# One block of the weighting by C moves from VectorE to GpSimd in a selective-scan kernel

## The chip, the cores and the metric

The kernel runs on one core of a Trainium2 chip. The metric is the device time of one execution in microseconds (us), the median of several runs.

## The reference, cut to what matters

Two layers of a model are computed on 2048 tokens of width 512: a state-space scan, a feed-forward layer with Hadamard transforms, a gated mixer, and a mixture of 64 experts, each behind a layer norm and added to the residual. The change acts in the scan, which has 16 states for each of 512 channels:

```
dA  = exp(einsum('bld,dn->bldn', delta, A))
dBx = einsum('bld,bln->bldn', delta * x, Bm)
def step(h, inp):
    dA_t, dBx_t, C_t = inp
    h = dA_t * h + dBx_t
    y_t = einsum('bdn,bn->bd', h, C_t)      # the weighting by C
    return (h, y_t)
```

## The kernel before

The tokens go through in four chunks of 512 (c = 0 to 3); the 512 channels are four blocks of 128 partitions. For each chunk and each of the 16 states n, VectorE multiplies u by a broadcast of B (`bx`), runs four scans in place in `bx`, one for each block, and multiplies all four blocks by a broadcast of C into `hc`; GpSimd then adds `hc` to `y`. TensorE makes both broadcasts as matmuls into a PSUM bank each (`PB`, `PC`), and ScalarE makes the decays. In the gaps (`side`) the feed-forward layer and the mixer of earlier chunks run on the same engines. In some states the bank of C is lent for other work (`borrowed_c`): then C is broadcast late in the state, after the bank has come back. Each engine works through its list in order and waits on semaphores of the others.

Of the kernel before, what the change touches and what calls it, by code (L numbers as in the profile page):

```python
# [13 lines left out]
P = 128  # L14
CH = 512
NCH = T // CH
TT = CH // P
KT = D // P
NS = 16
# [35 lines left out]
def build(nc, a):  # L55
# [5 lines left out]
    ALU, ACT, AX = mybir.AluOpType, mybir.ActivationFunctionType, mybir.AxisListType  # L61
    ds = bass.ds
    top = ExitStack()
    sem = lambda n: top.enter_context(nc.semaphore(n))

    def wait(eng, s, v):

        if not (isinstance(v, int) and v <= 0):
            eng.wait_ge(s, v)

    def sb(ctx, name, shape, dt=fp32):
        return ctx.enter_context(nc.sbuf_tensor(name, shape, dt))
# [30 lines left out]
    with top:  # L103
# [20 lines left out]
        with A:  # L124
# [26 lines left out]
            dtr = sb(A, "dtr", [R, CH])[:, :]  # L151
            xdr = [sb(A, f"xdr{i}", [P, CH], f32r) for i in range(2)]
            th = sb(A, "th", [P, 2, CH])
            one = sb(A, "one", [P, 1])
            minus_one = sb(A, "minus_one", [P, 1])

# [64 lines left out]
            S_fm = sem("fold_mm"); S_mh = sem("mixer_hi"); S_fl = sem("fold_lo"); S_wl = sem("plain_lo")  # L221
            S_ms = [sem("mixer_stored0"), sem("mixer_stored1")]
            S_ring = [sem(f"ring_in{i}") for i in range(RING)]; S_dk = sem("down_block_used")
            S_an = sem("decay_rates"); S_cs = sem("scales_ready"); S_st0 = sem("state_zeroed")
            S_xd = sem("xdbl_mm"); S_hi = sem("xdbl_hi"); S_h2 = sem("xdbl_split"); S_dt = sem("dt_mm")
            S_abs = sem("sp_abs"); S_exp = sem("sp_exp"); S_ln = sem("sp_ln"); S_rel = sem("sp_relu")
            S_sp = sem("sp_corrected"); S_ro = sem("sp_one_added"); S_rs = sem("sp_rounded"); S_co = sem("sp_rest"); S_dl = sem("delta_ready"); S_u = sem("u_ready"); S_yi = sem("y_init")
            S_bb = sem("b_bcast"); S_cb = sem("c_bcast"); S_dA = sem("dA_ready"); S_bm = sem("bx_made")
            S_sc = sem("scanned"); S_sv = sem("state_saved"); S_cm = sem("h_weighted"); S_ya = sem("y_added")
            S_yT = sem("y_transposed"); S_x1 = sem("x1_made")  # L230
            S_g = sem("gate_mm"); S_up = sem("up_mm"); S_th = sem("tanh_done"); S_hg = sem("half_gated")
            S_gt = sem("gated"); S_ah = sem("gated_hi"); S_al = sem("gated_lo")
            S_dm = sem("down_mm"); S_de = sem("down_added"); S_x3 = sem("x3_stored")
            S_fill = sem("slots_filled"); S_sm = sem("routing_constants"); S_bt = sem("triangle_ready")
            S_lg = sem("logits_mm"); S_r = sem("route_step"); S_ex = sem("route_exp"); S_pm = sem("place_mm")
            S_sct = [sem(f"rows_out{i}") for i in range(SLOTS)]
            S_xe = [sem(f"rows_in{i}") for i in range(DEEP)]
# [106 lines left out]
            with nc.Block() as block:  # L344
# [219 lines left out]
                def _(pe):  # L564
# [116 lines left out]
                    def bcast_c(c, n):  # L681
                        for slot in range(2):
                            if (c, n, slot) in borrowed_c:
                                pe.wait_ge(*returned(*borrowed_c[c, n, slot]))
                        wait(pe, S_cm, NS * c + n)
                        nc.tensor.matmul(PC[:, :], sel[:, NS + n:NS + n + 1].to_broadcast([P, P]), xdr[c % 2][:, :],  # L686
                                         start=True, stop=True).then_inc(S_cb, 1)

# [16 lines left out]
                    def borrowed(c, n, slot):  # L705

                        for b, lent in ((PC, borrowed_c), (PB, borrowed_b)):
                            if (c, n, slot) not in lent:
                                continue
                            what, of, i = lent[c, n, slot]  # L710
                            if (c, n, slot - 1) in lent:
                                pe.wait_ge(*returned(*lent[c, n, slot - 1]))
                            if b is PC:
                                wait(pe, S_cm, NS * c + n)
                            else:
                                pe.wait_ge(S_bm, NS * c + n + 1)
                            if what == "yT":
                                y_transposes(of, i, b)
                            elif what == "ffn_T":
                                transposes(n2, TT * of + i, i, b, spr[:, i, :])  # L720
                            elif what == "mixer_T":
                                transposes(n3, TT * of + i, i, b, spr[:, i, :])
                            elif what == "scan_T":
                                transposes(n1, TT * of + i, i, b, spr[:, i, :])
                            elif what == "xdbl":
                                xdbl(of, b)
                            else:
                                dt(of, i, b)
# [160 lines left out]
                def _(act):  # L889
# [81 lines left out]
                    def decay(c, n, k):  # L971
                        i = KT * (NS * c + n) + k
                        act.wait_ge(S_dl, c + 1)
                        wait(act, S_sc, i - 1)
                        nc.scalar.activation(dA[k % 2][:, :], dl[c % 2][:, k, :], ACT.Exp, scale=an[:, k, n:n + 1]).then_inc(S_dA, 1)  # L975
# [17 lines left out]
                    def normed(n, c, t, dst):  # L993
                        act.wait_ge(n.nb, c + 1)
                        nc.scalar.activation(dst, xall[:, c, t, :], ACT.Identity, bias=n.nbt[:, t:t + 1],
                                             scale=n.rst[:, t:t + 1]).then_inc(n.xn, 1)

                    def norms(c, n, m):

                        if c >= 1:  # L1000
                            if (n, m) == (1, 3):
                                for t in range(TT):
                                    normed(n2, c - 1, t, spr[:, t, :])
                            if (n, m) == (14, 1):
                                for t in range(TT):
                                    normed(n3, c - 1, t, spr[:, t, :])
                        if c + 1 < NCH and (n, m) in ((4, 3), (5, 2)):
                            for t in ((0, 1) if n == 4 else (2, 3)):
                                wait(act, n2.tp, TT * c)
                                wait(act, n1.tp, TT * (c + 1) + t - 1 if n == 5 else 0)  # L1010
                                normed(n1, c + 1, t, spr[:, t, :])
# [29 lines left out]
                    def states(c):  # L1041
                        for n in range(NS):
                            i = NS * c + n
                            side(state_at(c, n, 0))
                            decay(c, n, 2)
                            decay(c, n, 3)
                            norms(c, n, 0)
                            borrowed(c, n, 0)
                            side(state_at(c, n, 1))
# [6 lines left out]
                                softplus_ln(c + 1)  # L1056
                            side(state_at(c, n, 2))
                            norms(c, n, 2)
                            act.wait_ge(S_sc, KT * (i + 1))
                            nc.scalar.activation(state[:, :, n:n + 1], bx[:, :, CH - 1:CH], ACT.Copy).then_inc(S_sv, 1)  # L1060
                            if n + 1 < NS:
# [90 lines left out]
                def _(dve):  # L1152
# [163 lines left out]
                    def states(c):  # L1316
                        for n in range(NS):
                            i = NS * c + n
                            dve.wait_ge(S_bb, i + 1)
                            wait(dve, S_sv, i)  # L1320
                            wait(dve, S_cm, i)
                            dve.wait_ge(S_u, c + 1)
                            nc.vector.tensor_tensor(bx[:, :, :], u[:, :, :], PB[:, :].unsqueeze(1).to_broadcast([P, KT, CH]),  # L1323
                                                    ALU.mult).then_inc(S_bm, 1)
# [19 lines left out]
                            if n + 1 == NS and c + 1 < NCH:  # L1344
                                dve.wait_ge(S_bm, i + 1)
                                delta_x(c + 1)
                            dve.wait_ge(S_cb, i + 1)
                            dve.wait_ge(S_sc, KT * (i + 1))
                            wait(dve, S_ya, i)
                            nc.vector.tensor_tensor(hc[:, :, :], bx[:, :, :], PC[:, :].unsqueeze(1).to_broadcast([P, KT, CH]),  # L1350
                                                    ALU.mult).then_inc(S_cm, 1)
                            side(state_at(c, n, 3))
                            norms(c, n, 3)
# [52 lines left out]
                        dve.wait_ge(n4.bn, i + 1)  # L1406
                        nc.vector.bn_aggr(n4.mvt[:, i % TT, :], n4.st6[:, i % TT, :]).then_inc(n4.mv, 1)

                    nc.vector.memset(state[:, :, :], 0.0).then_inc(S_st0, 1)
                    nc.vector.memset(eps[:, :], EPS)  # L1410
                    nc.vector.memset(one[:, :], 1.0)
                    nc.vector.memset(minus_one[:, :], -1.0)
# [10 lines left out]
                    dve.wait_ge(S_cs, 3)  # L1423
                    nc.vector.tensor_scalar(cs[:, 0:M0], cs[:, 0:M0], 0.5 / (D * F0 ** 0.5), None, ALU.mult).then_inc(S_cs, 1)
                    nc.vector.tensor_scalar(cs[:, M0:M2], cs[:, M0:M2], 0.5, None, ALU.mult).then_inc(S_cs, 1)
                    dve.wait_ge(S_st0, 1)
                    first_head()
                    for c in range(NCH):
                        states(c)
                    for pos in range(DRAIN, TAIL):  # L1430
                        side(pos)
                        if pos == DRAIN + 11:
                            dve.wait_ge(S_sm, 16 * 4)
                            nc.vector.memset(ones[:, :], 1.0)
                            nc.vector.memset(chosen_sum[:, :], 0.0)
                            nc.vector.tensor_copy(before[:, :], before_f[:, :]).then_inc(S_bt, 1)
                        for c, t in mixer_T_in_drain:
                            if (c, t) == (3, 0) and pos == TURN + 2:
                                mixer_stats(c)
# [71 lines left out]
                def _(pool):  # L1511
                    def add(c, n):
                        i = NS * c + n
                        pool.wait_ge(S_cm, i + 1)
                        wait(pool, S_ya, i)
                        if n == 0:
                            pool.wait_ge(S_yi, c + 1)
                        nc.gpsimd.tensor_tensor(y[c % 2][:, :, :], y[c % 2][:, :, :], hc[:, :, :], ALU.add).then_inc(S_ya, 1)  # L1518

                    def gated_lo(h, j):  # L1520
                        i = first_pair[h] + j
# [47 lines left out]

                    def states(c):  # L1570
                        for n in range(NS):
                            for m in range(4):
                                side(state_at(c, n, m))
                                if state_at(c, n, m) - 1 in plain_at:
                                    plain_lo(plain_at[state_at(c, n, m) - 1])
                                if c >= 1 and (n, m) == (1, 2):
# [131 lines left out]
```

## Time and profile before

| what | value |
|---|---|
| time, median of 3 runs | 1709.13 us (1702.77 to 1710.74) |
| the profiled execution | 1722.31 us, span 1720.5 us |
| TensorE (PE) busy | 1505.0 us, 87% |
| VectorE (DVE) busy | 1049.3 us, 61% |
| ScalarE (ACT) busy | 587.0 us, 34% |
| GpSimd (POOL) busy | 784.6 us, 46% |
| weighting by C on DVE | 64 x 2.28 us |

The busy shares are averages over stages that differ: the scan ends near 1010 us of the span, and the rest, up to the end, is routing, the mixer's tail and the experts, in which VectorE has little to do. What the change is worth has to be read in the stretch where chunks one to three are scanned, and by which engine the others wait for there.

### The profile page before, as it was taken

How to read it: one execution, taken by the hardware profiler on the slowest of the kernel's cores; microseconds unless marked ns; L12 is line 12 of the kernel's file. 1: busy time of each engine (PE TensorE's matmuls, PEld its weight loads, DVE VectorE, ACT ScalarE, POOL GpSimd, SP SyncE). 2: the span in 40 equal slices, each digit the busy share in tenths (PEclk: the TensorE clock that was granted, in tenths of full speed). 3: DMA queues.
4: the chain of work that ended last, by engine and by line, in shares of the span. 5: the costliest groups of instructions: out<-in, count | busy, mean ns of one | idle time of the engine just before them, and what ended most of it. 6: DMA issues, size and time to landing. Idle time of an engine off the chain costs nothing. (4 is left out here: it accounts for less than half of the span.)

```text
span 1720.5 us, 18848 instructions
## 1 busy us (share of the span) xinstructions
PE 1505.0 (87%) x5792; PEld 1038.6 (60%) x5792; DVE 1049.3 (61%) x1535; ACT 587.0 (34%) x1050; POOL 784.6 (46%) x483
## 2 busy tenths in 40 slices
PE   6989966899857999888999989999985699999990
PEld 2444323577645777776787878888874355555550
DVE  4887679798789887889888865452454122222220
ACT  4444633343534244534333332121321133233220
POOL 3467854253744345634445434773257322222232
PEclk8999987999978999999999999999997799999995
DMA  6899764256663666667565557998761599999997
GB/s 205 247 281 266 213 199 163 73 157 190 202 180 126 187 205 213 188 202 268 154 186 186 173 166 248 369 370 256 241 211 54 174 327 324 321 317 311 305 252 135
DMA packets 193539, 380.39 MB, mean 221 GB/s; under 512 B 20994, under 2 KB 95106, under 8 KB 192944
## 3 DMA queue, kind: packets, MB, share of 16 engines
q1 hardware_dynamic: 165360, 322.89, 59.7%
q0 software_dynamic: 20032, 39.92, 9.8%
q10 hardware_dynamic: 8064, 16.55, 2.8%
q8 instruction: 42, 0.69, 0.2%
q14 instruction: 41, 0.34, 0.1%
HBM read 301.65 MB, written 124.35 MB: 248 GB/s over the span
## 5 line engine op out<-in xcount | busy, mean ns | idle before, releaser
L1518 POOL TENSOR_TENSOR y<-y,hc 128x2048 f32<-128x2048 f32 x64 | 293.1, 4579 | 255.5 <-DVE hc L1350 255.5
L598 PE MATMUL bank<-tokT,ring 128*128 128x512 f32 x768 | 309.1, 402 | 13.9 <-DVE xall L1202 7.2
L1332 DVE TENSOR_TENSOR_SCAN bx<-bank,state,bx 128x512 f32<-128x512 f32 x256 | 312.7, 1267 | 0.8
L600 PE MATMUL bank<-tokT,ring 128*128 128x512 f32 x768 | 303.7, 395 | 0.0
L599 PE MATMUL bank<-tokT,ring 128*128 128x512 f32 x768 | 303.4, 395 | 0.0
L975 ACT ACTIVATE bank<-dl,an 128x512 f32<-128x512 f32 x256 | 171.0, 684 | 330.6 <-DVE bx L1332 330.5
L1524 POOL TENSOR_TENSOR act<-th,act 128x512 fp32r<-128x512 f32 x88 | 116.0, 1318 | 260.3 <-ACT act L899 259.7
L854 PE MATMUL bank<-wgu,xeT 128*128 128x384 f32 x512 | 178.5, 492 | 5.9 <-DMA wde<-wd_in 4.5
L598 PEld LDWEIGHTS bank<-tokT,ring 128*128 128x128 f32 x768 | 146.8, 191 | 50.6 <-issue 17.6
L600 PEld LDWEIGHTS bank<-tokT,ring 128*128 128x128 f32 x768 | 146.7, 191 | 32.4
L610 PE MATMUL bank<-ring,act 128*128 128x512 f32 x352 | 143.7, 408 | 24.7 <-DVE th L1182 19.4
L599 PEld LDWEIGHTS bank<-tokT,ring 128*128 128x128 f32 x768 | 146.8, 191 | 29.8
L1350 DVE TENSOR_TENSOR hc<-bx,bank 128x2048 f32<-128x2048 f32 x64 | 146.0, 2282 | 26.2 <-PE bank L686 25.6
L1323 DVE TENSOR_TENSOR bx<-u,bank 128x2048 f32<-128x2048 f32 x64 | 146.0, 2281 | 11.9 <-PE bank L678 8.8
L1600 POOL DMA_INDIRECT slots<-row,idx x128 | 127.0, 992 | 53.9 <-issue 41.4
L612 PE MATMUL bank<-ring,act 128*128 128x512 f32 x352 | 140.6, 399 | 0.0
L611 PE MATMUL bank<-ring,act 128*128 128x512 f32 x352 | 140.5, 399 | 0.0
L1175 DVE SCALAR_TENSOR_TENSOR th<-th,bank 128x512 f32<-128x512 f32 x96 | 65.7, 684 | 111.9 <-ACT th L894 96.7
L854 PEld LDWEIGHTS bank<-wgu,xeT 128*128 128x128 f32 x512 | 93.1, 192 | 60.4 <-issue 6.7
L1652 POOL DMA_INDIRECT acc<-ye,tok x32 | 49.3, 1541 | 163.6 <-DMA acc<-ye,tok 129.6
L871 PE MATMUL bank<-wde,hT 96*128 96x512 f32 x256 | 120.6, 593 | 0.5 <-DVE hT L1500 0.5
L1490 DVE SCALAR_TENSOR_TENSOR te<-te,bank 128x192 f32<-128x192 f32 x64 | 22.7, 354 | 154.0 <-ACT te L1123 154.0
(151 smaller groups left out, 2106.3 us busy)
## 6 DMA issues: line engine op xcount, KB each, us to landing
ring<-w_all SPq DMA_DIRECT2D x286, 512.0 KB
wgu<-wgu_in SPq DMA_DIRECT2D x64, 768.0 KB
wde<-wd_in SPq DMA_DIRECT2D x64, 384.0 KB
slots<-empty_in SPq DMA_DIRECT2D x16, 1154.0 KB, 8.8
w_all<-staged_u SPq DMA_DIRECT2D x64, 256.0 KB, 3.1
xe<-slots ACTq DMA_DIRECT2D x56, 288.5 KB
w_all<-fst SPq DMA_DIRECT2D x48, 256.0 KB, 3.8
w_all<-staged_d SPq DMA_DIRECT2D x32, 256.0 KB, 3.8
```

What stands on the lines that cost most here:

```text
L598: nc.tensor.matmul(b[:, :], w[:, k, 0, :], x[:, 0, k, :], start=(k == 0), stop=False)
L599: nc.tensor.matmul(b[:, :], w[:, k, 0, :], x[:, 1, k, :], start=False, stop=False)
L600: last = nc.tensor.matmul(b[:, :], w[:, k, 1, :], x[:, 0, k, :], start=False, stop=(k == KT - 1))
L610: nc.tensor.matmul(PF[t][:, :], act8[:, 0, j, tok], w[:, 0, :], start=(j == 0), stop=False)
L611: nc.tensor.matmul(PF[t][:, :], act8[:, 0, j, tok], w[:, 1, :], start=False, stop=False)
L612: last = nc.tensor.matmul(PF[t][:, :], act8[:, 1, j, tok], w[:, 0, :], start=False, stop=(j == pairs - 1))
L854: last = nc.tensor.matmul(CG[i % 2][:, 0:2 * FE], xeT[:, i % 2, k, :], wgu[i][:, k, :], start=(k == 0), stop=(k == KT - 1))
L975: nc.scalar.activation(dA[k % 2][:, :], dl[c % 2][:, k, :], ACT.Exp, scale=an[:, k, n:n + 1]).then_inc(S_dA, 1)
L1323: nc.vector.tensor_tensor(bx[:, :, :], u[:, :, :], PB[:, :].unsqueeze(1).to_broadcast([P, KT, CH]), ALU.mult).then_inc(S_bm, 1)
L1332: nc.vector.tensor_tensor_scan(bx[:, k, :], dA[k % 2][:, :], bx[:, k, :], state[:, k, n:n + 1], ALU.mult, ALU.add).then_inc(S_sc, 1)
L1350: nc.vector.tensor_tensor(hc[:, :, :], bx[:, :, :], PC[:, :].unsqueeze(1).to_broadcast([P, KT, CH]), ALU.mult).then_inc(S_cm, 1)
L1518: nc.gpsimd.tensor_tensor(y[c % 2][:, :, :], y[c % 2][:, :, :], hc[:, :, :], ALU.add).then_inc(S_ya, 1)
```

## The change

In chunks one to three ScalarE copies the broadcast of C from `PC` into SBUF (`pc`). GpSimd multiplies the first block of `bx` by that copy, and VectorE multiplies the three other blocks. Chunk 0 is as before. The place of the copy in ScalarE's list and of the multiplication in GpSimd's depends on whether the bank of C is lent in that state. Two semaphores whose waits another one covers are dropped (not shown below).

```diff
+            pc = sb(A, "pc", [P, CH])
...
 # PE, bcast_c (and the same line before a lent PC is written)
                         wait(pe, S_cm, NS * c + n)
+                        wait(pe, S_cc, NS * (c - 1) + n)
...
 # ACT
+                    def c_copied(c, n):
+                        i = NS * c + n
+                        act.wait_ge(S_cb, i + 1)
+                        wait(act, S_cw, i - NS)
+                        nc.scalar.activation(pc[:, :], PC[:, :], ACT.Copy).then_inc(S_cc, 1)
...
                             decay(c, n, 2)
                             decay(c, n, 3)
+                            lent = (c, n, 0) in borrowed_c or (c, n, 1) in borrowed_c
+                            if c and not lent:
+                                c_copied(c, n)
                             norms(c, n, 0)
...
                             norms(c, n, 2)
+                            if c and lent:
+                                c_copied(c, n)
                             act.wait_ge(S_sc, KT * (i + 1))
                             nc.scalar.activation(state[:, :, n:n + 1], bx[:, :, CH - 1:CH], ACT.Copy).then_inc(S_sv, 1)
...
 # DVE, ahead of bx
                             wait(dve, S_cm, i)
+                            wait(dve, S_cw, i - NS)
...
 # DVE, ahead of hc
                             dve.wait_ge(S_cb, i + 1)
+                            wait(dve, S_cc, i - NS + 1)
                             dve.wait_ge(S_sc, KT * (i + 1))
                             wait(dve, S_ya, i)
-                            nc.vector.tensor_tensor(hc[:, :, :], bx[:, :, :], PC[:, :].unsqueeze(1).to_broadcast([P, KT, CH]),
+                            k0 = 1 if c else 0
+                            nc.vector.tensor_tensor(hc[:, k0:KT, :], bx[:, k0:KT, :], PC[:, :].unsqueeze(1).to_broadcast([P, KT - k0, CH]),
                                                     ALU.mult).then_inc(S_cm, 1)
...
 # POOL
                     def add(c, n):
                         i = NS * c + n
                         pool.wait_ge(S_cm, i + 1)
+                        wait(pool, S_cw, i - NS + 1)
                         wait(pool, S_ya, i)
...
+                    def weighted(c, n):
+                        i = NS * c + n
+                        pool.wait_ge(S_cc, i - NS + 1)
+                        pool.wait_ge(S_sc, KT * i + 1)
+                        pool.wait_ge(S_ya, i)
+                        nc.gpsimd.tensor_tensor(hc[:, 0, :], bx[:, 0, :], pc[:, :], ALU.mult).then_inc(S_cw, 1)
...
                         for n in range(NS):
+                            lent = (c, n, 0) in borrowed_c or (c, n, 1) in borrowed_c
                             for m in range(4):
                                 side(state_at(c, n, m))
+                                if c and m == (3 if lent else 1):
+                                    weighted(c, n)
```

## Rows read from the trace of the kernel before

**Rows 1.** Windows view, three stretches of the scan; busy us (x instructions) by engine.

```profile
310.00:530.00 220.00, 185.86 (x731) 138.71 (x729) 180.93 (x160) 95.30 (x161) 105.64 (x47) 0.91 0.53 158
530.00:770.00 240.00, 216.63 (x909) 170.81 (x910) 198.38 (x191) 101.63 (x171) 117.66 (x57) 0.95 0.65 196
770.00:1010.00 240.00, 223.44 (x982) 182.03 (x981) 209.00 (x195) 87.62 (x152) 112.11 (x48) 0.98 0.59 184
```

**Rows 2.** Line groups of VectorE, 310 to 1010 us: busy, mean ns, idle before.

```profile
L1350 DVE TENSOR_TENSOR hc<-bx,bank 128x2048 f32<-128x2048 f32 x47 | 107.3, 2282 | 20.0 <-PE bank L686 19.5
...
L1175 DVE SCALAR_TENSOR_TENSOR th<-th,bank 128x512 f32<-128x512 f32 x64 | 43.7, 683 | 48.5 <-ACT th L894 48.5
```

**Rows 3.** Costliest groups of the page, whole span: GpSimd and ScalarE.

```profile
L1518 POOL TENSOR_TENSOR y<-y,hc 128x2048 f32<-128x2048 f32 x64 | 293.1, 4579 | 255.5 <-DVE hc L1350 255.5
...
L975 ACT ACTIVATE bank<-dl,an 128x512 f32<-128x512 f32 x256 | 171.0, 684 | 330.6 <-DVE bx L1332 330.5
L1524 POOL TENSOR_TENSOR act<-th,act 128x512 fp32r<-128x512 f32 x88 | 116.0, 1318 | 260.3 <-ACT act L899 259.7
```

More of the change, by code:

```diff
@@ L223, in build @@
             S_ring = [sem(f"ring_in{i}") for i in range(RING)]; S_dk = sem("down_block_used")
-            S_an = sem("decay_rates"); S_cs = sem("scales_ready"); S_st0 = sem("state_zeroed")
+            S_an = sem("decay_rates"); S_cs = sem("scales_ready")
             S_xd = sem("xdbl_mm"); S_hi = sem("xdbl_hi"); S_h2 = sem("xdbl_split"); S_dt = sem("dt_mm")
@@ L228, in build @@
             S_bb = sem("b_bcast"); S_cb = sem("c_bcast"); S_dA = sem("dA_ready"); S_bm = sem("bx_made")
-            S_sc = sem("scanned"); S_sv = sem("state_saved"); S_cm = sem("h_weighted"); S_ya = sem("y_added")
+            S_sc = sem("scanned"); S_sv = sem("state_saved"); S_cm = sem("h_weighted"); S_cw = sem("h_first_block_weighted"); S_cc = sem("c_copied"); S_ya = sem("y_added")
             S_yT = sem("y_transposed"); S_x1 = sem("x1_made")
@@ L233, in build @@
             S_dm = sem("down_mm"); S_de = sem("down_added"); S_x3 = sem("x3_stored")
-            S_fill = sem("slots_filled"); S_sm = sem("routing_constants"); S_bt = sem("triangle_ready")
+            S_fill = sem("slots_filled"); S_sm = sem("routing_constants")
             S_lg = sem("logits_mm"); S_r = sem("route_step"); S_ex = sem("route_exp"); S_pm = sem("place_mm")
@@ L714, in borrowed @@
                                 wait(pe, S_cm, NS * c + n)
+                                wait(pe, S_cc, NS * (c - 1) + n)
                             else:
@@ L1407, in finished @@
                         nc.vector.bn_aggr(n4.mvt[:, i % TT, :], n4.st6[:, i % TT, :]).then_inc(n4.mv, 1)
-                    nc.vector.memset(state[:, :, :], 0.0).then_inc(S_st0, 1)
+                    nc.vector.memset(state[:, :, :], 0.0)
                     nc.vector.memset(eps[:, :], EPS)
@@ L1425, in _ @@
                     nc.vector.tensor_scalar(cs[:, M0:M2], cs[:, M0:M2], 0.5, None, ALU.mult).then_inc(S_cs, 1)
-                    dve.wait_ge(S_st0, 1)
+                    dve.wait_ge(S_const, 1)
                     first_head()
@@ L1435, in _ @@
                             nc.vector.memset(chosen_sum[:, :], 0.0)
-                            nc.vector.tensor_copy(before[:, :], before_f[:, :]).then_inc(S_bt, 1)
+                            nc.vector.tensor_copy(before[:, :], before_f[:, :])
                         for c, t in mixer_T_in_drain:
```

## The prediction

> The change acts in the scan part, about 310 to 1010 us. There neither engine rules alone: TensorE is busy for 186 to 223 us of the three stretches of 220, 240 and 240 us, and VectorE for 181 to 209 us [rows 1]. Each stands still at times for the other: TensorE is idle for 74 us of the 700 and VectorE for 112 us, of which 48.5 us are waits for the tanh on ScalarE and 19.5 us waits for the broadcast of C [rows 1, 2].
>
> The change takes a quarter of a 2282 ns multiplication off VectorE in 48 states: 0.57 us each, 27 us in all [rows 2]. GpSimd gets a multiplication of 128x512, 1.32 us by its nearest row, on top of an addition of 4.58 us [rows 3]; the three stretches leave it idle for half the time [rows 1], so it should keep up. ScalarE gets a copy, about 0.68 us by its nearest row [rows 3].
>
> Not all of the 27 us comes back. In 22 of the 48 states the bank of C is lent out, and C is broadcast only at the end of the state: there VectorE, which must now also wait for the copy, loses up to about 0.7 us and wins 0.57, so I count these as nothing. The other 26 states win 26 x 0.57 = 15 us. Where TensorE is the one that is always busy, which I estimate as half of the time, VectorE's win only becomes idle time. What is left is about 7 to 8 us, and VectorE's tanh waits may grow by a little through the copies.
>
> The strongest way to end on the other side: ScalarE's in-order copies, put ahead of the tanh and of the saved state, delay the tanh by 0.68 us in most states and the late copies lengthen the lent states, so that more is lost than the 15 us; then the kernel takes about 1722 us.
>
> I predict 1701 us, 8 times in 10 between 1686 and 1717 us; chances 0.46 faster by over 0.5%, 0.36 within 0.5%, 0.18 slower by over 0.5%.

## The result and the profile after

The changed kernel takes 1725.82 us (median of 10 runs, 1721.42 to 1727.75) against 1707.77 us before: ratio 1.0089, with a 95% interval of 1.0067 to 1.0111. By the ratio it is slower by about 15 us; the two medians lie 18 us apart, as the runs of the kernel before are spread over 18 us.

| what | before | after |
|---|---|---|
| the profiled execution, span | 1720.5 us | 1724.9 us |
| scan of chunks one to three, from the first `bx` to the end of the last `hc` | 283.5 to 1008.4: 724.9 us | 283.9 to 1024.2: 740.3 us |
| from there to the experts' first matmul | 343.1 us | 335.5 us |
| VectorE busy, whole span | 1049.3 us | 1025.8 us |
| ScalarE busy | 587.0 us | 611.0 us |
| GpSimd busy | 784.6 us | 847.6 us |

The two spans differ by only 4.4 us because the profiled execution of before was a long one (1722.31 us, above each of its timed runs): it lost some 7 us behind the scan, in a stretch that takes 335 to 336.5 us in all other traces of this study, and from the experts' first matmul to the end it took 369.0 us against 365.2. The part that the change touches is the scan, and it grew by 15.4 us, as much as the ratio gives.

The windows view of the changed kernel, the same three stretches as [rows 1] (columns: busy us and instructions of TensorE, weight loads, VectorE, ScalarE, GpSimd; granted clock; DMA share; GB/s):

```profile
310.00:530.00 220.00, 185.19 (x716) 137.98 (x715) 170.16 (x158) 102.69 (x176) 122.98 (x61) 0.89 0.51 154
530.00:770.00 240.00, 218.88 (x913) 172.87 (x912) 187.88 (x187) 106.80 (x182) 138.02 (x71) 0.94 0.65 197
770.00:1010.00 240.00, 220.13 (x947) 178.23 (x945) 197.38 (x193) 93.66 (x164) 129.82 (x64) 0.96 0.58 182
```

VectorE is busy for 33 us less in these 700 us (588 to 555), ScalarE for 19 and GpSimd for 55 us more, and TensorE gets no further: the freed time became idle time. The granted clock of TensorE, as a share of 2.4 GHz, is lower as well (its two levels are 1.2 and 2.4 GHz, and a figure between 0.5 and 1 is a stretch at both): 0.89, 0.94 and 0.96 against 0.91, 0.95 and 0.98. Over the whole scan of chunks one to three TensorE is busy for 653.5 us after the change and 643.7 before, with 2659 and 2658 matmuls: the same work takes it 9.8 us longer. This repeats: the mean clock of the ten timed runs of the changed kernel is 0.936, that of the 31 runs of the kernel before beside the first four experiments 0.942.

The groups of VectorE in the changed kernel from 310 to 1020 us say where the idle time lies (busy us, mean ns, then idle time before them and what ended it):

```profile
L1338 DVE TENSOR_TENSOR bx<-u,bank 128x2048 f32<-128x2048 f32 x46 | 105.0, 2282 | 29.2 <-POOL hc L1544 15.6 <-PE bank L679 12.4 <-DVE hc L1367 1.1
L1367 DVE TENSOR_TENSOR hc<-bx,bank 128x1536 f32<-128x1536 f32 x46 | 80.4, 1748 | 26.1 <-ACT pc L1005 14.7 <-PE bank L688 10.4 <-DVE bx L1347 0.6
...
L1189 DVE SCALAR_TENSOR_TENSOR th<-th,bank 128x512 f32<-128x512 f32 x64 | 43.7, 683 | 62.5 <-ACT th L897 62.5
```

The product `bx` of the kernel before, 310 to 1010 us:

```profile
L1323 DVE TENSOR_TENSOR bx<-u,bank 128x2048 f32<-128x2048 f32 x46 | 104.9, 2281 | 10.8 <-PE bank L678 8.8 <-DVE hc L1350 2.0
```

Beside this and [rows 2]: the weighting fell from 2282 to 1748 ns, but waits now 26.1 us instead of 20.0, over half of it for the copy `pc`; the wait for the tanh rose from 48.5 to 62.5 us; and the product `bx` of the next state, which waited for 10.8 us and for nothing on GpSimd, waits for 29.2 us, 15.6 of them for GpSimd's multiplication. The page and the view of the tile `pc` of the changed kernel give the prices that [rows 3] stood for (the second fence: minimum, median and maximum ns):

```profile
L1536 POOL TENSOR_TENSOR y<-y,hc 128x2048 f32<-128x2048 f32 x64 | 292.9, 4577 | 116.8 <-DVE hc L1367 115.9
...
L1550 POOL TENSOR_TENSOR act<-th,act 128x512 fp32r<-128x512 f32 x88 | 115.9, 1317 | 239.7 <-ACT act L902 239.6
```

```profile
L1005 ACT ACTIVATE pc<-bank x48: 577/597/601, 292.4 to 1021.7; 128x512 f32<-128x512 f32 x48
L1544 POOL TENSOR_TENSOR hc<-bx,pc x48: 1268/1294/2362, 293.1 to 1022.4; 128x512 f32<-128x512 f32 x48
```

The addition and the subtraction on GpSimd are as long as before (4.58 and 1.32 us); the copy takes 0.60 us and the multiplication 1.29 us, near the estimates of 0.68 and 1.32. So no price of one instruction was far wrong; what was wrong is when these instructions run and what waits for them. The timeline of the changed kernel around the end of state 1 of chunk two, a lent state, shows it (start us, us; in brackets the idle time before and what ended it):

```profile
554.45 0.60 ACT L1005 ACTIVATE pc<-bank 128x512 f32<-128x512 f32 x1 [2.07 <-PE bank L688]
...
557.09 1.74 DVE L1367 TENSOR_TENSOR hc<-bx,bank 128x1536 f32<-128x1536 f32 x1
...
557.91 0.62 ACT L902 ACTIVATE act<-th 128x512 fp32r<-128x512 f32 x1
...
558.67 1.27 POOL L1550 TENSOR_TENSOR act<-th,act 128x512 fp32r<-128x512 f32 x1 [2.98 <-ACT act L902]
...
559.89 1.27 POOL L1544 TENSOR_TENSOR hc<-bx,pc 128x512 f32<-128x512 f32 x1
561.29 4.53 POOL L1536 TENSOR_TENSOR y<-y,hc 128x2048 f32<-128x2048 f32 x1
561.39 2.29 DVE L1338 TENSOR_TENSOR bx<-u,bank 128x2048 f32<-128x2048 f32 x1 [1.58 <-POOL hc L1544]
```

GpSimd could have multiplied at 555.7 us: the copy was done at 555.05, its own last work at 555.68, and the scan of block 0 long before. But in its list the multiplication stands behind the subtraction L1550, which waits for ScalarE's gated copy L902, and that stands behind the end of the scans in ScalarE's list. GpSimd stood idle for 2.98 us with work that was ready, and VectorE, which may not overwrite `bx` while GpSimd reads it, then stood idle for 1.58 us.

### The profile page after: what moved, and what is told of

Same layout as the page of the kernel before. It is cut to its first block, busy times and chain, and to the rows that moved or that the text cites. A ratio compares the mean times of both kernels' runs of the same rounds, so it can differ in the third digit from the quotient of the medians.

```text
span 1724.9 us, 19128 instructions
## 1 busy us (share of the span) xinstructions
PE 1507.7 (87%) x5792; PEld 1042.3 (60%) x5792; DVE 1025.8 (59%) x1535; ACT 611.0 (35%) x1098; POOL 847.6 (49%) x531
## 4 chain that ended last, share of the span: by engine, by line
PE 41%; DMA 3%; issue 3%; DVE 2%; POOL 1%; ACT 1%; SPq 0%; DVEq 0%; POOLq 0%; ACTq 0%
PE bank L857 9%; PE bank L874 6%; PE bank L599 5%; PE bank L601 5%; PE bank L600 5%; PE bank L611 3%; PE bank L613 2%; PE bank L612 2%; DMA wde<-wd_in 2%; PE bank L848 1%; POOL slots L1629 1%; DMA acc<-ye,tok 1%; PE bank L569 1%; DVE bx L1347 1%; PE bank L866 1%
## 5 line engine op out<-in xcount | busy, mean ns | idle before, releaser
L599 PE MATMUL bank<-tokT,ring 128*128 128x512 f32 x768 | 309.6, 403 | 13.3 <-DVE xall L1216 7.6
L1347 DVE TENSOR_TENSOR_SCAN bx<-bank,state,bx 128x512 f32<-128x512 f32 x256 | 312.5, 1266 | 0.8
L1550 POOL TENSOR_TENSOR act<-th,act 128x512 fp32r<-128x512 f32 x88 | 115.9, 1317 | 239.7 <-ACT act L902 239.6
L611 PE MATMUL bank<-ring,act 128*128 128x512 f32 x352 | 146.9, 417 | 32.8 <-DVE th L1196 32.8
L1338 DVE TENSOR_TENSOR bx<-u,bank 128x2048 f32<-128x2048 f32 x64 | 146.0, 2281 | 30.4 <-POOL hc L1544 15.6
L613 PE MATMUL bank<-ring,act 128*128 128x512 f32 x352 | 142.4, 405 | 0.0
L612 PE MATMUL bank<-ring,act 128*128 128x512 f32 x352 | 142.4, 405 | 0.0
L1367 DVE TENSOR_TENSOR hc<-bx,bank 128x1536 f32<-128x1536 f32 (+1 forms) x64 | 120.4, 1881 | 33.8 <-ACT pc L1005 17.2
```

The lines of the kernel that those rows point to most:

```text
L599: nc.tensor.matmul(b[:, :], w[:, k, 0, :], x[:, 0, k, :], start=(k == 0), stop=False)
L611: nc.tensor.matmul(PF[t][:, :], act8[:, 0, j, tok], w[:, 0, :], start=(j == 0), stop=False)
L612: nc.tensor.matmul(PF[t][:, :], act8[:, 0, j, tok], w[:, 1, :], start=False, stop=False)
L613: last = nc.tensor.matmul(PF[t][:, :], act8[:, 1, j, tok], w[:, 0, :], start=False, stop=(j == pairs - 1))
L1347: nc.vector.tensor_tensor_scan(bx[:, k, :], dA[k % 2][:, :], bx[:, k, :], state[:, k, n:n + 1], ALU.mult, ALU.add).then_inc(S_sc, 1)
```

## The experiments

Two theories. Theory 1: the copy in ScalarE's in-order list is the cost. Theory 2: GpSimd's multiplication is the cost, by the time at which it runs. Each of the six kernels was run in 3 rounds beside the kernel before (median 1712.26 us beside three_blocks and first_no_copy, 1710.62 us beside the four others). The scan is measured on one traced execution each, from the start of the first `bx` product of chunk one to the end of the last weighting, against 724.9 us before:

| kernel | scan | against before | median | ratio (95% interval) |
|---|---|---|---|---|
| three_blocks | 711.5 us | -13.4 | 1703.28 us | 0.9953 (0.9924 to 0.9981) |
| first_no_copy | 711.9 us | -13.0 | 1699.93 us | 0.9941 (0.9912 to 0.9970) |
| gp_first | 722.0 us | -2.9 | 1711.45 us | 1.0014 (0.9987 to 1.0041) |
| no_copy | 721.2 us | -3.7 | 1714.77 us | 1.0021 (0.9988 to 1.0054) |
| unlent_only | 728.5 us | +3.6 | 1710.40 us | 0.9993 (0.9968 to 1.0019) |
| copy_only | 736.4 us | +11.5 | 1725.24 us | 1.0073 (1.0041 to 1.0104) |
| the change | 740.3 us | +15.4 | 1725.82 us | 1.0089 (1.0067 to 1.0111) |

Scan and median agree within 8 us; runs of one kernel lie up to 21 us apart, so a median says little about steps of 3 us. The length of one state, from the start of its `bx` product to that of the next, is the same to a few hundredths of a us in many states of different kernels and chunks (state 4 of the three chunks took 14.51, 14.51 and 14.52 us before), so it shows the steps better. It does so only where the granted clock of TensorE is the same: state 12 has the same 45 matmuls in each kernel and chunk, and it takes 10.53 to 10.59 us where the clock granted in it is 0.99 or 1.00, and 12.14 to 13.34 us where it is 0.77 to 0.86. These are the windows of state 12 of chunk three, before and after the change:

```profile
946.47:957.05 10.58, 10.35 (x45) 8.56 (x46) 9.38 (x8) 3.42 (x6) 6.03 (x3) 1.00 0.49 151
960.20:972.35 12.15, 11.92 (x45) 9.70 (x46) 8.84 (x8) 4.01 (x7) 9.41 (x4) 0.86 0.47 128
```

Some states, as us more or less than before (n.m is state m of chunk n):

```
chunk.state       before  copy_only  three_blocks  no_copy  gp_first  the change
2.8  not lent      13.32    0.00       -0.21        -0.20    -0.52      -0.53
2.4  not lent      14.51   +0.48       -0.14        -0.14    +0.34      +0.34
1.5  lent          13.21   +0.53       -0.54        -0.51    +0.17      +0.14
2.1  lent          14.73    0.00       -0.15        +1.51    -0.14      +1.51
2.10 lent          17.80    0.00       -0.15        +1.56    -0.15      +1.55
1.6  lent          14.64   +0.29       +0.01        -0.01    -0.05      +2.67
1.7  lent          14.82   -0.01        0.00         0.00     0.00      -2.72
sum of 22 lent             +5.3        -7.5         +0.8     -2.0      +11.3
sum of 26 others           +6.2        -5.9         -4.4     -0.9       +4.1
```

**GpSimd's multiplication moved ahead (gp_first).**

```diff
                             for m in range(4):
+                                if c and lent and m == 3:
+                                    weighted(c, n)
                                 side(state_at(c, n, m))
-                                if c and m == (3 if lent else 1):
+                                if c and not lent and m == 1:
                                     weighted(c, n)
```

> The changed kernel with one move: in lent states GpSimd's multiplication stands ahead of the subtraction of the gated activations in its list, instead of behind it. Theory 2 (VectorE's 15.6 us of waits for GpSimd's late multiplication are the cost): about 1710 us. Theory 1 (the copy on ScalarE): the waits for GpSimd mostly go, but ScalarE's tanh and copies of the gated activations are as late as before, so only a part comes back, 1717 to 1724 us.

Measured: 1711.45 us, ratio 1.0014, and a scan 18.3 us shorter than that of the change. The same place of the timeline of this kernel:

```profile
549.97 0.60 ACT L1005 ACTIVATE pc<-bank 128x512 f32<-128x512 f32 x1 [3.19 <-PE bank L688]
...
550.65 1.29 POOL L1544 TENSOR_TENSOR hc<-bx,pc 128x512 f32<-128x512 f32 x1 [0.56 <-ACT pc L1005]
...
551.50 1.74 DVE L1367 TENSOR_TENSOR hc<-bx,bank 128x1536 f32<-128x1536 f32 x1
...
552.32 0.62 ACT L902 ACTIVATE act<-th 128x512 fp32r<-128x512 f32 x1
...
553.08 1.29 POOL L1550 TENSOR_TENSOR act<-th,act 128x512 fp32r<-128x512 f32 x1 [1.14 <-ACT act L902]
...
554.15 2.28 DVE L1338 TENSOR_TENSOR bx<-u,bank 128x2048 f32<-128x2048 f32 x1
```

The multiplication now runs before VectorE's own part, `bx` follows without a wait, and in VectorE's groups the wait for GpSimd is gone while the waits for ScalarE are not:

```profile
L1338 DVE TENSOR_TENSOR bx<-u,bank 128x2048 f32<-128x2048 f32 x46 | 105.0, 2282 | 10.7 <-PE bank L679 8.9 <-DVE hc L1367 1.7
L1367 DVE TENSOR_TENSOR hc<-bx,bank 128x1536 f32<-128x1536 f32 x47 | 82.2, 1749 | 29.6 <-ACT pc L1005 19.0 <-PE bank L688 9.6 <-DVE bx L1347 1.0
```

This is what theory 2 expected. One move of one line takes the slowdown away, and leaves no gain. A part of the 18.3 us came with the clock: state 12 of the three chunks, in which nothing waits for GpSimd, is 4.8 us shorter in this trace than in that of the change, at a granted clock of 0.85, 0.99 and 1.00 instead of 0.78, 0.80 and 0.86. TensorE stood idle for as long at the turn to state 12 of chunk three in both traces (0.63 and 1.89 us in the change, 0.62 and 1.87 here), so why the clock fell in one of them only is not shown.

**The copies taken away (no_copy).**

```diff
-                            if c and not lent:
-                                c_copied(c, n)
...
-                            if c and lent:
-                                c_copied(c, n)
...
-                            wait(dve, S_cc, i - NS + 1)
...
-                        pool.wait_ge(S_cc, i - NS + 1)
+                        pool.wait_ge(S_cb, i + 1)
...
+                    nc.vector.memset(pc[:, :], 1.0)
```

> The changed kernel without ScalarE's copies and the waits on them: GpSimd multiplies the first block by a tile of ones that is filled once, after the broadcast of C as a signal, so the first block is not weighted by C. Theory 1 (the copy in ScalarE's in-order list is the cost: 0.6 us each ahead of the tanh, and in lent states a standstill until the late broadcast): the added 18 us go and a part of the 27 us taken off VectorE shows, 1695 to 1704 us. Theory 2 (GpSimd's slow or late multiplication is the cost, and VectorE's next product waits for it): with the multiplication still there in the same place the time stays at 1718 to 1726 us.

Measured: 1714.77 us, ratio 1.0021, between the two expectations. The states tell the two costs apart: 2.1 and 2.10 are as long as in the change (+1.51 and +1.56), so there the late multiplication needs no copy to be late (VectorE's `bx` waits 1.57 and 1.62 us for it); in 2.4 and 1.5 the loss is gone.

**The copies alone (copy_only).**

```diff
-                        wait(act, S_cw, i - NS)
...
-                            k0 = 1 if c else 0
+                            k0 = 0
...
-                                if c and m == (3 if lent else 1):
-                                    weighted(c, n)
```

> The kernel before plus the 48 copies of C on ScalarE with VectorE's and TensorE's waits on them; nothing reads the copy, and VectorE weights all four blocks as before. Theory 1 (the copy is the cost): slower than the changed kernel, since the cost is paid and the 0.57 us per state isn't won, 1728 to 1742 us. Theory 2 (GpSimd's multiplication is the cost): near the kernel before, 1708 to 1714 us.

Measured: 1725.24 us, ratio 1.0073: about 12 us for the copies and the waits on them alone, below what theory 1 needs and far above what theory 2 allows. So neither holds alone. What a copy costs in a state that isn't lent is seen in state 4 of chunk one, first in the timeline of before, then in that of this kernel:

```profile
356.39 0.61 ACT L899 ACTIVATE act<-th 128x512 fp32r<-128x512 f32 x1
...
356.91 0.67 ACT L894 ACTIVATE th<-bank,gsh 128x512 f32<-128x512 f32 x1
...
357.61 0.69 DVE L1175 SCALAR_TENSOR_TENSOR th<-th,bank 128x512 f32<-128x512 f32 x1 [1.94 <-ACT th L894]
```

```profile
357.02 0.58 ACT L1004 ACTIVATE pc<-bank 128x512 f32<-128x512 f32 x1
...
357.50 0.62 ACT L902 ACTIVATE act<-th 128x512 fp32r<-128x512 f32 x1
...
358.02 0.68 ACT L897 ACTIVATE th<-bank,gsh 128x512 f32<-128x512 f32 x1
...
358.73 0.69 DVE L1188 SCALAR_TENSOR_TENSOR th<-th,bank 128x512 f32<-128x512 f32 x1 [2.43 <-ACT th L897]
```

The copy goes in ahead of the gated copy and of the tanh that VectorE is already waiting for; VectorE's wait grows from 1.94 to 2.43 us, and this 0.49 us is the 0.48 us by which the state grows.

**The lent states put back (unlent_only).**

```diff
+            shared = [(c, n) for c in range(1, NCH) for n in range(NS)
+                      if not any((c, n, slot) in borrowed_c for slot in range(2))]
+            shared_before = lambda c, n: sum(q < (c, n) for q in shared)
...
-                            if c and lent:
-                                c_copied(c, n)
...
-                            k0 = 1 if c else 0
+                            k0 = 1 if (c, n) in shared else 0
...
-                                if c and m == (3 if lent else 1):
+                                if (c, n) in shared and m == 1:
```

> The changed kernel with the 22 lent states put back as they were before (no copy there, VectorE weights all four blocks); the 26 other states keep copy and GpSimd. By the states' periods in the two traces the lent states lost 13.7 us and the others 4.1 us: then 1711 to 1714 us. If the loss of a lent state is only moved to the next states when it is taken away (TensorE sets the pace), more of the 18 us stays, 1717 us or more. If my forecast for the others (15 us of gain, half of it kept) were right, about 1700 us.

The 13.7 us in that text is a sum of mine that went wrong; by the states the lent ones lost 11.3 and the others 4.1 us, together the 15.4. Measured: 1710.40 us, ratio 0.9993. Most of the loss is in the lent states; the other 26, with the work moved in them, bring nothing. The scan of this kernel's trace is 3.6 us longer than before, 1.6 us of it in state 12 of chunk three, at a granted clock of 0.86 instead of 1.00.

**VectorE's saving alone (three_blocks).** In the kernel before, one edit:

```diff
-                            nc.vector.tensor_tensor(hc[:, :, :], bx[:, :, :], PC[:, :].unsqueeze(1).to_broadcast([P, KT, CH]),
+                            k0 = 1 if c else 0
+                            nc.vector.tensor_tensor(hc[:, k0:KT, :], bx[:, k0:KT, :], PC[:, :].unsqueeze(1).to_broadcast([P, KT - k0, CH]),
```

> The kernel before with one edit: in chunks one to three VectorE weights only three blocks and nobody weights the fourth (its product is left out; an old one is added instead), so there is no copy, no work and no wait for GpSimd: what 48 x 0.57 = 27 us off VectorE are worth by themselves. If VectorE's time is worth half, as I forecast: about 1696 us against 1710 before. If the time off VectorE mostly turns into waits for the tanh and for TensorE, in the states in which VectorE doesn't set the pace: 1702 to 1707 us, with unlent states like the fourth, eleventh and fourteenth shorter by 0.15 us instead of 0.57.

Measured: 1703.28 us, ratio 0.9953 (about 8 us), and a scan shorter by 13.4 us. The weighting fell from 2.28 to 1.75 us, 48 x 0.53 = 25 us off VectorE, of which the traced scan shows half and the time, by the ratio, a third. Of the 13.4 us, 3.9 lie in states 1.1 and 1.12, where the granted clock was 0.95 and 1.00 in this trace instead of 0.88 and 0.83. In states like 2.4 only 0.14 us come through. The end of state 4 of chunk one shows why, first before, then in this kernel:

```profile
361.23 2.28 DVE L1350 TENSOR_TENSOR hc<-bx,bank 128x2048 f32<-128x2048 f32 x1
...
363.42 0.68 DVE L1175 SCALAR_TENSOR_TENSOR th<-th,bank 128x512 f32<-128x512 f32 x1
```

```profile
356.16 1.75 DVE L1351 TENSOR_TENSOR hc<-bx,bank 128x1536 f32<-128x1536 f32 x1
...
357.50 0.67 ACT L894 ACTIVATE th<-bank,gsh 128x512 f32<-128x512 f32 x1
...
358.20 0.69 DVE L1175 SCALAR_TENSOR_TENSOR th<-th,bank 128x512 f32<-128x512 f32 x1 [0.29 <-ACT th L894]
```

VectorE is done with the weighting at 357.91 and waits until 358.20 for a tanh; before, the two met without a wait. The tanh comes no sooner because it stands in ScalarE's list behind the saved state, two decays and a gated copy, which start when the scans of the state have ended.

**Both costs away (first_no_copy).** The edits of no_copy and of gp_first together.

> The changed kernel without the copies (GpSimd multiplies the first block by a tile of ones, so it is not weighted by C) and with GpSimd's multiplication ahead of the subtraction in lent states: both suspected costs away. If the late multiplication and the copy are the whole cost, it ends where the kernel with three blocks and nothing for GpSimd ends, within 3 us in the length of the scan. If the multiplication on GpSimd has a cost of its own (a later addition to y, slower VectorE beside it), it is slower than that by over 5 us, and more than a few states still show VectorE waiting for GpSimd.

Measured: 1699.93 us, ratio 0.9941, and a scan within 0.4 us of that of three_blocks. With its place and the copy mended, GpSimd's work is free, and the two costs are the whole cost. The steps of the scan, one after the other: VectorE's saving -13.4, GpSimd's work +0.4, the copies +10.1 (to 722.0), the late place +18.3 (to 740.3). In the other order the late place costs 9.3 and the copies 19.1 us. The timed runs don't bear out this difference between the orders: by the ratios the late place costs 13 us beside the copies (1.0014 to 1.0089) and 14 us without them (0.9941 to 1.0021), and the copies cost 12 us either way (0.9941 to 1.0014, 1.0021 to 1.0089), each give or take some 6 us. So the two costs are about equally large, and that each makes the other worse by 9 us is not shown beyond these single traces.

Where the 18.3 us of the late place lie in the traces can be told. VectorE's `bx` waits for GpSimd in nine places of the changed kernel. Six of these waits, in states 1.10, 2.0, 2.1, 2.10, 3.0 and 3.1, stay: the six states take 9.7 us more than with the multiplication moved ahead. Another 8.4 us lie in five states in which `bx` doesn't wait for GpSimd and the granted clock differs: 4.8 in state 12 of the three chunks, and 3.6 in states 2.2 and 3.2, at 0.79 and 0.80 instead of 1.00 and 0.97. The two longest waits, 2.91 us each in states 1.6 and 2.6, are given back. The timeline of the changed kernel in the lent state 1.6 shows also how copy and late place work together there:

```profile
392.30 0.60 ACT L1005 ACTIVATE pc<-bank 128x512 f32<-128x512 f32 x1 [3.84 <-PE bank L688]
...
392.98 1.75 DVE L1367 TENSOR_TENSOR hc<-bx,bank 128x1536 f32<-128x1536 f32 x1 [2.89 <-ACT pc L1005]
...
394.11 0.62 ACT L902 ACTIVATE act<-th 128x512 fp32r<-128x512 f32 x1
...
394.88 1.29 POOL L1550 TENSOR_TENSOR act<-th,act 128x512 fp32r<-128x512 f32 x1 [5.56 <-ACT act L902]
...
396.13 1.29 POOL L1544 TENSOR_TENSOR hc<-bx,pc 128x512 f32<-128x512 f32 x1
...
397.64 2.29 DVE L1338 TENSOR_TENSOR bx<-u,bank 128x2048 f32<-128x2048 f32 x1 [2.91 <-POOL hc L1544]
```

ScalarE stands still for 3.84 us until the late broadcast; after the copy it saves the state and makes two decays, and its gated copy comes at 394.11. GpSimd waits 5.56 us for that, and VectorE 2.91 us for GpSimd. The loss of 2.67 us is given back at once, because state 7 waits for TensorE in any case (-2.72).

## Why the prediction was wrong

The forecast was 1701 us, between 1686 and 1717 us; the kernel took 1725.8 us. Two costs that the forecast put at next to nothing, each about as large as the other, outweighed the saving. One is the late place of GpSimd's multiplication in GpSimd's list, the other ScalarE's copies. Taking either away brings the time back to that of the kernel before: with the multiplication moved ahead the kernel took 1711.45 us (ratio 1.0014), without the copies 1714.77 us (1.0021). With both away it took 1699.93 us (0.9941). Point by point:

- **What VectorE's saving is worth: about right in size, the reason right in part.** The forecast was that half of what comes off VectorE shows in the time, since for half of the time TensorE is the engine that is always busy. With the fourth block simply left out in chunks one to three, nobody doing it, VectorE's work fell by 48 x 0.53 = 25 us, the traced scan by 13.4 us and the time by about 8 us (ratio 0.9953). In state 12 of chunk three, where TensorE is busy for 10.3 of 10.6 us, nothing of the saving shows, as the forecast had it. But in state 4 of each chunk 0.14 to 0.15 us of 0.53 show, and in the one that was looked at VectorE's next wait ends with a tanh that stands behind the end of the scans in ScalarE's list, and not with TensorE's work. In the 26 states that the forecast counted, 5.9 of 26 x 0.53 = 13.8 us showed in the scan. And 3.9 of the 13.4 us came with a higher granted clock in two states, so that half of it showed in the scan is in part luck.
- **"It should keep up", of GpSimd: this is the step that failed.** The reason given was that GpSimd is idle for half of the time. It is, but an engine that works through its list in order is not free when it is idle: it is often waiting for the instruction at the head of its list. In 16 of the 22 states that lend out the bank of C, the last thing ahead of the new multiplication was the subtraction of the gated activations, which waits for ScalarE until after the last scan. In state 1 of chunk two it could have run 4 us earlier. It ran late, and VectorE's next product, which overwrites what GpSimd reads, waited for it for 15.6 us in nine places. With that one multiplication moved ahead of the subtraction and nothing else changed, the kernel took 1711.45 us, a ratio of 1.0014 to the kernel before instead of 1.0089: 13 us less, and 18.3 us less of the traced scan, 4.8 us of it in states that wait for nothing of GpSimd's and ran at a higher granted clock.
- **The lent states counted "as nothing": wrong by that same step.** There the wait for the copy was set against VectorE's saving. They lost 11.3 us in the change, and won 2.0 us with the multiplication moved ahead. Put back as they were, with the change in the other 26 states alone, the kernel took 1710.40 us, the time before (ratio 0.9993).
- **The other 26 states were to win 15 us, half of it kept, with tanh waits growing "a little": the copies' term was mis-sized.** These states lost 4.1 us. In state 4 of chunk one a copy of 0.6 us ahead of a tanh that VectorE is waiting for costs 0.48 us of the state, and the saving brings only 0.15 us there. The copies alone, with nothing reading them and nothing taken off VectorE, made the kernel slower by 0.7%, 12 us (1725.24 us). With the multiplication moved ahead, the copies cost 10.1 us of scan: that kernel without its copies took 1699.93 us, the only form of the work on GpSimd that was faster than before (its first block is not weighted by C). So even with the right order the copies ate the saving.
- **The rival that was named** (the copies delay the tanh and lengthen the lent states, 1722 us) had the copies' share of it, and for them alone nearly the size; it did not see GpSimd's queue, without which the change would have come out even.

What no run separates is the clock's share. The scan of the changed kernel has TensorE busy for 9.8 us longer on the same matmuls, at a mean granted clock of 0.92 instead of 0.94 over the scan. Clock and waits changed together, and the traces don't show why the clock fell in one kernel and not in another.

Was VectorE slowed down by GpSimd working beside it? No: its scans take 1266 ns in the mean against 1267 ns before, the product `bx` 2281 ns in both, and with GpSimd's multiplication in the right place and no copies the scan is as long as without any work for GpSimd (711.9 and 711.5 us). The Trainium skill, "GPSIMD Engine Reference", section "4.1 Engine selection", puts an elementwise operation with two inputs on GpSimd at about twice VectorE's time. The trace agrees in kind: 1.29 us for a block that costs VectorE 0.53 us, with one of VectorE's inputs in PSUM. That price was known and was not the trouble.

That the broadcast must be copied at all follows from the Trainium skill, "PSUM — Partial Sum Buffer", section "The four PSUM rules", by which GpSimd cannot read PSUM; no run here tried it.

## What to carry to other kernels

When work moves to an engine with idle time, look up what stands ahead of it in that engine's list and what that waits for, in each variant of the loop; the idle share says nothing about it, and moving one line was worth 13 us here. Look also at who may not go on until the moved work is done, and at what the helper step (a copy) delays on the engine that has to make it. And test the saving by itself, by leaving the work out: of 25 us taken off VectorE 8 showed in the time and 13 in the traced scan, so the move could afford at most that for all its costs. When states are compared one by one, compare the granted clock in them first: one and the same state took 10.6 us at 1.00 and 12.1 to 13.3 us at 0.77 to 0.86.

## What the runs showed of the hardware that was not expected

One of the 48 multiplications on GpSimd took 2.36 us instead of 1.29. The timeline of the changed kernel shows what ran beside it:

```profile
524.92 2.28 DVE L1278 TENSOR_TENSOR u<-dl,y 128x2048 f32<-128x2048 f32 x1
...
525.98 2.36 POOL L1544 TENSOR_TENSOR hc<-bx,pc 128x512 f32<-128x512 f32 x1 [7.51 <-ACT pc L1005]
```

`u` is a product of VectorE with both inputs in SBUF. It ends at 527.20, 1.22 us into the multiplication, and what is left of the 2.36 us is 1.14, nearly a whole multiplication: it looks as if GpSimd made next to no progress until VectorE was done. Without the copies, where the same product overlapped by 1.84 us, the multiplication took 2.99 us, and 2.99 - 1.84 = 1.15. Beside the weighting, the scans and the product `bx`, which have one input in PSUM, it took its 1.29 us. The Trainium skill, "SBUF — State Buffer", section "SBUF: two separate sides", says that a VectorE operation with two SBUF inputs and a GpSimd operation that reads SBUF lock each other out for a whole instruction; the two cases agree with it. The other such product, `u` of chunk three, runs beside the subtraction of the gated activations in all eight traces, that of the kernel before too: the subtraction takes 3.41 to 3.43 us instead of 1.32 and ends 1.15 to 1.17 us after the product. The slow multiplication cost nothing here: state 15 of chunk one, in which it falls, is 0.55 us shorter than before.
